# The class of a pixel by a maximum and four index searches, in place of ties, ranks and a best rank

### What does this kernel compute?

```python
sim = jnp.einsum('bchw,nc->bnhw', _l2_normalize(features, axis=1), _l2_normalize(centroids, axis=1))
idx = jnp.argmax(sim, axis=1)
mask = jax.nn.one_hot(idx, N, axis=1, dtype=features.dtype)
sum_x = jnp.einsum('bnhw,bchw->bnc', mask, features)
count = jnp.sum(mask, axis=(2, 3))[:, :, None]
cent = sum_x / jnp.maximum(count, 1.0)
delta = jnp.einsum('bnhw,bnc->bchw', mask, cent) - features
alpha = jnp.exp(-jnp.mean(jnp.square(delta), axis=1, keepdims=True))
x = features + alpha * delta
out = jnp.einsum('bchw,oc->bohw', x, fc_w[:, :, 0, 0]) + fc_b[None, :, None, None]
return jax.nn.relu(out)
```

### What does the change do?

The row maximum `best` stays. For each of the four tiles one `max_index` then looks for that maximum (given eight times over) in the tile's 80 similarities and writes eight positions, of which the first is used. The comparison with the maximum, the product with the order and the second maximum go; `order` counts up from 0, and the mask compares it with the position. All four searches stand ahead of `lower(h, 0)`.

```diff
-        tied = sb("tied", [P, T, N], BF16)
         order = sb("order", [P, T, N], BF16)
         best = sb("best", [P, T])
-        best_rank = sb("best_rank", [P, T])
+        found = sb("found", [P, T, 8], U32)
...
-            nc.gpsimd.iota(order_i, pattern=[[0, T], [-1, N]], base=N,
+            nc.gpsimd.iota(order_i, pattern=[[0, T], [1, N]], base=0,
...
                 nc.vector.reduce_max(best[:, :], sim_ps[:, :, :], AX_X).then_inc(s_best, 1)
+
+            def find(g, t):
                 dve.wait_ge(s_best, g + 1)
-                nc.vector.tensor_tensor(tied[:, :, :], sim_ps[:, :, :], per_class(best[:, :]),
-                                        ALU.is_equal).then_inc(s_tied, 1)
+                nc.vector.max_index(found[:, t, :], best[:, t:t + 1].to_broadcast([P, 8]),
+                                    sim_ps[:, t, :]).then_inc(s_found, 1)
...
-            def ranks(g):
-                dve.wait_ge(s_tied, g + 1)
-                nc.vector.tensor_tensor(tied[:, :, :], tied[:, :, :], order[:, :, :],
-                                        ALU.mult).then_inc(s_rank, 1)
-
-            def best_ranks(g):
-                dve.wait_ge(s_rank, g + 1)
-                nc.vector.reduce_max(best_rank[:, :], tied[:, :, :], AX_X).then_inc(s_best_rank, 1)
...
-                dve.wait_ge(s_best_rank, g + 1)
-                nc.vector.tensor_tensor(mask[:, g % 2], order[:, :, :], per_class(best_rank[:, :]),
+                dve.wait_ge(s_found, T * (g + 1))
+                nc.vector.tensor_tensor(mask[:, g % 2], order[:, :, :], per_class(found[:, :, 0]),
                                         ALU.is_equal).then_inc(s_mask, 1)
-                nc.vector.tensor_scalar(index[:, g % LAG, :], best_rank[:, :], -1.0, float(N),
-                                        ALU.mult, ALU.add).then_inc(s_index, 1)
+                nc.vector.tensor_copy(index[:, g % LAG, :], found[:, :, 0]).then_inc(s_index, 1)
...
                 if inside(g):
-                    ties(g)
+                    bests(g)
+                    for t in range(T):
+                        find(g, t)
                 if inside(h):
                     lower(h, 0)
-                if inside(g):
-                    ranks(g)
-                if inside(h):
                     lower(h, 1)
                 if inside(g):
-                    best_ranks(g)
                     masks(g)
...
-                wait(pe, s_tied, g)
+                wait(pe, s_found, T * g)
```

More of the change, by code:

```diff
@@ L100, in centre_smoothing_conv_kernel @@
         s_best = sem("s_best")
-        s_tied = sem("s_tied")
-        s_rank = sem("s_rank")
-        s_best_rank = sem("s_best_rank")
+        s_found = sem("s_found")
         s_mask = sem("s_mask")
@@ L292, in move, with bests @@
                                                    ALU.mult, ALU.add).then_inc(s_moved, 1)
-            def ties(g):
+            def bests(g):
                 dve.wait_ge(s_sim, g + 1)
```

### Where does the old version spend its time?

The page is one execution under the profiler, slowest core; times in us unless marked ns, Lnnn a source line. Parts: engine busy times, 40 slices in busy tenths (PEclk is TensorE's granted clock), DMA queues, the critical chain, the costliest instruction groups (busy, mean ns, idle before and its releaser), DMA issues.

```text
span 4283.7 us, 78442 instructions
## 1 busy us (share of the span) xinstructions
PE 3866.2 (90%) x26630; PEld 3489.8 (81%) x26630; DVE 3766.5 (88%) x7226; ACT 3069.8 (72%) x7689; POOL 2273.6 (53%) x2057
## 2 busy tenths in 40 slices
PE   8899999999999999999999999999999999999876
PEld 7788888888888888888888888888888888888755
DVE  7798898989989899898999989899898998989865
ACT  4577777777777777777777777777777777777766
POOL 0255555555555555555555555555555555555565
PEclk9999999999999999999999999999999999999989
DMA  4466666666666666666666666666666666666554
GB/s 117 146 199 193 193 198 193 195 190 198 195 193 198 193 198 194 193 197 190 196 196 197 195 194 195 192 200 195 194 196 192 199 195 191 195 194 195 182 162 153
DMA packets 379405, 812.18 MB, mean 190 GB/s; under 512 B 49712, under 2 KB 51328, under 8 KB 379008
## 3 DMA queue, kind: packets, MB, share of 16 engines
q1 hardware_dynamic: 280704, 538.59, 39.0%
q0 software_dynamic: 98304, 268.57, 21.7%
HBM read 537.22 MB, written 269.75 MB: 188 GB/s over the span
## 4 chain that ended last, share of the span: by engine, by line
DVE 61%; issue 14%; PE 10%; ACT 8%; DMA 3%; POOL 2%; DVEq 0%; ACTq 0%; POOLq 0%; SPq 0%
DVE near L290 19%; DVE x_lo L332 14%; DVE moved_lo L307 11%; PE back_ps L430 8%; DVE near L348 7%; ACT moved_hi L220 6%; DVE best_rank L317 4%; DVE tied L312 3%; POOL near L191 2%; DMA near<-centre_table,index 2%; DVE index L325 2%; PE xt_ps L405 1%; ACT x_hi L231 1%; DVE mask L323 1%; ACT image L226 1%
## 5 line engine op out<-in xcount | busy, mean ns | idle before, releaser
L191 POOL DMA_INDIRECT near<-centre_table,index x2048 | 2272.0, 1109 | 1989.1 <-PE back_ps L430 1198.2
L220 ACT ACTIVATE moved_hi<-back_ps 128x512 fp32r<-128x512 f32 x1024 | 558.3, 596 | 942.6 <-PE back_ps L430 942.5
L396 PEld LDWEIGHTS sim_ps<-class_t,stage 128*128 128x128 f32 x8192 | 994.9, 192 | 47.9 <-issue 7.5
L307 DVE TENSOR_TENSOR moved_lo<-back_ps,moved_hi 128x512 fp32r<-128x512 f32 x1024 | 701.4, 687 | 338.3 <-ACT moved_hi L220 338.0
L396 PE MATMUL sim_ps<-class_t,stage 128*128 128x80 f32 x8192 | 980.3, 273 | 7.1 <-DVE tied L300 5.6
L430 PE MATMUL back_ps<-ident,near 128*128 128x128 f32 x4096 | 565.4, 282 | 363.4 <-DVE near L290 363.4
L290 DVE SCALAR_TENSOR_TENSOR near<-near,alpha,image 128x256 f32<-128x256 f32 x2048 | 852.6, 477 | 1.0 <-ACT alpha L242 1.0
L441 PE MATMUL conv_ps<-moved_hi,w_hi 128*128 128x512 f32 x2048 | 819.9, 400 | 15.2 <-ACT moved_hi L220 15.0
L238 ACT ACTIVATE junk<-near 128x256 bf16<-128x256 f32 x2048 | 823.2, 414 | 3.6 <-DVE near L348 3.6
L441 PE MATMUL conv_ps<-moved_hi,w_lo 128*128 128x512 f32 x2048 | 818.7, 400 | 0.0
L430 PEld LDWEIGHTS back_ps<-ident,near 128*128 128x128 f32 x4096 | 443.7, 142 | 447.9 <-DVE near L290 447.2
(11 more groups left out here) (45 smaller groups left out, 3163.0 us busy)
## 6 DMA issues: line engine op xcount, KB each, us to landing
stage<-in_x_dram SPq DMA_DIRECT2D x512, 512.0 KB, 4.0
out_dram<-result SPq DMA_DIRECT2D x512, 512.0 KB
near<-centre_table,index POOLq DMA_INDIRECT x2048
centre_table<-centre SPq DMA_DIRECT2D x16, 80.0 KB, 1.6
near<-in_L_conv_fc_w_dram SPq DMA_DIRECT2D x1, 256.0 KB, 2.6
near<-in_L_conv_centroids_dram SPq DMA_DIRECT2D x1, 80.0 KB, 2.0
bias<-in_L_conv_fc_b_dram SPq DMA_DIRECT2D x1, 1.0 KB, 2.5
```

Source lines behind the costliest of these rows:

```text
L191: pool.indirect_dma_start(near[:, h % 3, t, :], None, tables[h // BLOCKS % 2], bass.IndirectOffsetOnAxis(ap=index[:, h % LAG, t:t + 1], ax ...
L220: nc.scalar.activation(moved_hi[:, k], back_ps[k][:, :], ACT.Copy).then_inc(s_moved_hi, 1)
L307: nc.vector.tensor_tensor(moved_lo[:, k], back_ps[k][:, :], moved_hi[:, k].bitcast(FP32), ALU.subtract).then_inc(s_moved_lo, 1)
L396: last = nc.tensor.matmul(sim_ps[:, t, :], stage[:, g % 2, k, t * P:(t + 1) * P], class_t[:, k, :], start=(k == 0), stop=(k == KC - 1))
```

### How long did it take before?

| What | us or share |
|---|---|
| time, median of three runs | 4290.69 us |
| profiled execution: time, span | 4285.52, 4283.7 us |
| PE busy | 3866.2 us, 90% |
| DVE busy | 3766.5 us, 88% |
| ACT busy | 3069.8 us, 72% |
| POOL busy | 2273.6 us, 53% |
| DVE, tied (L300) x512 | 251.2 us, mean 491 ns |
| DVE, tied times order (L312) x512 | 161.5 us, mean 315 ns |
| DVE, best_rank (L317) x512 | 243.3 us, mean 475 ns |
| DVE, wait of moved_lo (L307) for ACT | 338.0 us, 512 times |

### What was expected?

The loop move, turning back, turning, ScalarE's two reads, x_lo, differences was taken to bound steady steps, untouched by the change; 5 to 13 us gained at image ends gave about 4281 us, 8 times in 10 between 4272 and 4292.

### What happened to the run time?

Change in run time: -0.3%.

| | before | after |
|---|---|---|
| time, median of 13 runs each | 4291.09 us (4285.82 to 4298.75) | 4278.92 us (4274.05 to 4286.74) |
| ratio | 1 | 0.997, 95% interval 0.9962 to 0.9978 |
| span of the profiled execution | 4283.7 us | 4275.0 us |

The change takes 12.2 us, 0.3%.

What follows compares the result with a forecast made beforehand.

Steps and rivals of the forecast that it cites:

- x_lo is already held by x_hi, and nothing is gained in the steady steps: Steady steps: x_lo starts 1.05 us after x_hi's start and still waits for it; nothing gained in some 477 steps.
- The price of a search: VectorE: a search of 80 costs 0.25 us, up to 0.42 with a separate load; 1.0 to 1.7 us a step.
- The room for four searches: VectorE: 1.07 us between tied's start and moved_lo plus 0.8 us removed behind it give 1.86 us; the searches fit.
- a search of over 0.46 us: VectorE, way to slower: such searches no longer fit; at 0.55 us the step grows 0.34 us, about 4450 us; slower 0.14.
- At the ends of images the centres come 0.3 to 0.8 us earlier, 5 to 13 us in all: Ends of the 16 images: the gather from new centres holds up differences; centres 0.3 to 0.8 us earlier gain 5 to 13 us.

### Why the prediction came out right, and where its mechanism was too simple

The main cause of the outcome: in each step ScalarE writes x_hi, the leading part of the turned pixels, and VectorE then writes x_lo, the rest, for which it needs x_hi. The change brings VectorE to x_lo about 0.8 us earlier, partly by less work (121.5 us of busy time in 512 steps, 0.24 us each) and partly because the searches fill a wait of 0.58 us. But in the steady steps (some 477, in which two groups of pixels are in work) x_lo already started only when x_hi was finished, so that all of it became waiting there. The step is 8.03 us long before and after; VectorE's wait for x_hi went from 31.4 us in 45 waits to 414.9 us in 497. The 12.2 us that were gained lie at the ends of the 16 images, where three steps take 26.21 us instead of 27.18: the first gather from the new class centres takes 1.07 us on average instead of 2.65, and the differences that wait for it start 0.97 us earlier. 4281 us were forecast and 4278.9 measured.

- "x_lo is already held by x_hi, and nothing is gained in the steady steps" was right, and was shown from both sides. When ScalarE writes x_hi before its other copy of the same tile, the changed kernel falls to 3986.4 us, with steps of 7.31 us bound by TensorE; the same edit in the kernel before gives 4258.5 us, since there the old class search ends only 0.09 us ahead of x_hi. And three unread searches added to every step of the changed kernel leave the steady step at 8.03 us, while the wait ahead of x_lo shrinks from 0.82 to 0.17 us. The profile before gave this away by a distance, not by a wait: x_lo started 1.05 us after x_hi's start, much as in the early steps (1.04 us), where it openly waited. The chain of waits had put the step down to VectorE, because its previous instruction ended at the same moment.
- The price of a search was put at 0.25 to 0.42 us; it takes 0.22 us from one to the next (0.07 and 0.24 us, overlapping). The Trainium skill, page "VectorE: DVE Perf Modes", section "Two Vector instructions with no wait between them", lists it as two instructions, and the trace agrees: each is a MATCH_VALUE_LOAD and a FIND_INDEX8. The room for four searches was put at 1.86 us a step. That was right: 0.9 us are used, and with eight more searches (1.72 us) most steps grew by 0.82 us, which leaves 0.9 us of room. That a search of over 0.46 us would have made the kernel slower fits this, though no run had a slower search.
- "At the ends of images the centres come 0.3 to 0.8 us earlier, 5 to 13 us in all" was right in place, but that the size came out has luck in it. At an image's end VectorE makes the class centres, SyncE writes them to a table, and GpSimd gathers from it for the next differences. The write of the table is issued 0.82 us earlier, and 0.97 us an end is gained. The step between the two, that the gather passes the earlier centres on, does not hold: the write lands 2.65 us after its issue on average, where it was 1.73, and the first gather begins at 7.06 us into the step, where it was 6.96. It ends earlier (8.14 instead of 9.61 us) because it is shorter. With the centres moved behind x_lo, 2.05 us later, only 13 us were lost and not 33; with the old search and the centres 1.0 us earlier, 6 us were gained and not 16. With three unread searches behind the centres the first gather ended at 9.4 us again, although the table's write was issued as early as in the changed kernel; the ratio was then 0.998 against 0.997, with overlapping intervals, so how much of the 12.2 us is the shorter gather is not shown by these two alone. With the load of the next pixels held back in both, the same searches cost 27 us (0.9977 against 0.9914). Behind the gather that load takes a part: held back until the gather had landed, it brought the changed kernel to 4253.7 us, but the kernel before only 4 us.
- What makes the first gather long can be read from the traces: VectorE's instructions with two tiles from SBUF, here differences (pixels less centres) and move (pixels moved towards centres). In the kernel before it begins anywhere between 6.84 and 7.77 us and always ends 0.82 us after VectorE's move. Over the whole execution all 515 long gathers that began beside such an instruction end 0.82 us after the end of one, and none of 1374 that began beside an instruction with at most one tile from SBUF is long. In the changed kernel the three centre operations fit into VectorE's new room, move ends 0.67 us earlier in that step (8.12 instead of 8.79 us), and the gather mostly gets in ahead of its end. The Trainium skill, page "GPSIMD Engine Reference", section "8. Key points", says that GpSimd shares its SBUF interfaces with VectorE and contends with instructions that have two SBUF inputs. The trace agrees, by these numbers, though no run took those inputs away. It stays open why this gather is held through all of differences and move in some kernels and gets in at the end of one of their instructions in others.

### What carries over to other kernels?

Where an instruction starts as its own engine's previous one ends, look for a second releaser that ends at the same time: compare its distance to each candidate with a stretch in which it openly waits for that one. If two limits lie that close, taking one away alone gains next to nothing, and both together may gain much (here 0.3% and 0.6% alone, 7% together). A transfer that is not urgent can be held out of the way of one that is, but only pays once that one is itself the last to arrive. Where a gather issued by GpSimd is urgent, see what VectorE does beside it: here it took 0.95 us beside instructions with one tile from SBUF, and up to 3.2 us beside instructions with two. No run here moved a gather for that reason.

### What did the runs show of the hardware?

With eight index searches added to every step, their results unread, the first 240 us of the changed kernel ran at a lower granted clock. The view by windows (us, busy time and instructions of PE, PEld, DVE, ACT, POOL, granted clock, DMA share, GB/s), with the eight searches and in the changed kernel:

```profile
60.00:120.00 60.00, 46.42 (x288) 44.41 (x288) 42.93 (x247) 17.00 (x18) 0.00 (x0) 0.78 0.26 76
```

```profile
60.00:120.00 60.00, 52.04 (x442) 49.94 (x440) 42.87 (x162) 27.16 (x28) 0.00 (x0) 1.00 0.42 122
```

A mean of 0.78 lies between the two levels, 1.2 GHz (0.5) and 2.4 GHz (1.0). TensorE did 288 matmuls here where it does 442, waiting for VectorE in between. So work added to VectorE cost more there than its own length: 1.72 us of searches made a step of the first image 2.44 us longer (6.87 instead of 4.43 us), whereas three searches, 0.65 us, with a clock of 0.95 to 0.99 in the first 180 us, made it 0.58 us longer.

Later the clock fell more seldom. The same view over 260 us of steady steps, with the eight searches and in the changed kernel:

```profile
2000.00:2260.00 260.00, 225.88 (x1508) 205.75 (x1507) 253.25 (x1015) 174.38 (x435) 110.86 (x116) 0.96 0.54 175
```

```profile
2000.00:2260.00 260.00, 239.77 (x1676) 217.47 (x1674) 228.61 (x616) 191.87 (x482) 142.13 (x129) 1.00 0.63 196
```

In this stretch TensorE's turning back waits 35.1 us in all for VectorE's move, where it waits 19.9 in the changed kernel, and the falls to 0.5, some 3.4 us each, go with steps of 9.5 us instead of 8.85, about one in four.
